# A two-layer mixture-of-experts kernel: combine weights carried in the gathered rows, result rows summed by adding DMAs

### What does this kernel compute?

```python
def _L0_ffn_ref(x, gate_w, w11, w33, w22, sw1, sw2, sw3):
    xf = x.reshape(-1, DIM)                # 1024 x 256
    w, idx = _gate(xf, gate_w)             # sigmoid, best 4 of 8 groups, best 6 of their experts, weights sum to 2.5
    c = jnp.zeros((T, E), xf.dtype).at[jnp.arange(T)[:, None], idx].add(w)
    g = jnp.einsum('td,eid->tei', xf, w11)
    u = jnp.einsum('td,eid->tei', xf, w33)
    act = jax.nn.silu(g) * u
    y = jnp.einsum('tei,te,edi->td', act, c, w22)
    shared = jax.nn.silu(xf @ sw1.T) * (xf @ sw3.T) @ sw2.T
    return (y + shared).reshape(x.shape)
...
def hbitlinear(x, w, bits):
    xh = fwht(x)
    xq = act_quant(xh, bits)
    wq = weight_quant(w)                   # ternary, scaled by the mean of |w|
    return jnp.einsum('bsh,oh->bso', xq, wq)
...
h = jnp.square(jax.nn.relu(hbitlinear(hidden_states, w_up, 8)))
out = hbitlinear(h, w_down, 8)
...
x = x + _L0_ffn_ref(_L0_cond_ref(x, itok_B_0_7, L0_cond_weights, fside_8xS_0), ...)
x = x + _L1_ffn_ref(_L1_cond_ref(x, itok_B_0_7, L1_cond_weights), L1_ffn_w_up, L1_ffn_w_down)
```

### What was edited?

Each row of the token table in DRAM becomes 288 values long: 256 of the token and its 32 combine weights (zero for experts not chosen). The weights are computed between the one-hot steps and stored into the table behind the expert loads, and the gathers wait for them. VectorE multiplies each result row by its weight while it copies it from PSUM; the diagonals, the sums on TensorE and the additions on VectorE are gone. The result rows are added straight into the layer's output tiles by accumulating indirect DMAs, six to a token tile, each behind the one before on the same tile, with the token tiles interleaved in groups of 3, 3 and 2. They wait for the stores up to the last expert tile that is used, rounded up to four steps, a number read at run time, not for all 40 steps. The last 16 tile places of the result table are first filled with zeros. GpSimd's gathers are written out without a loop, read their indices where they lie and have 8 buffers instead of 4; a buffer is free once its results are copied. The loop is unrolled by 8. The scales of the second layer's weights, their rounding and the conditioning matrices move into the loop. A result row's place becomes tile times 128 plus slot. Cut to its core:

```diff
 TILES_MAX = N * TOPK // P + E - 1
 TILES = -(-TILES_MAX // 8) * 8
-UNROLL = 4
+UNROLL = 8
+YR = 4
+GROUPED = ((0, 1, 2), (3, 4, 5), (6, 7))
+ROW = D + E
 STEPS = TILES // 2
...
                 load_experts(e)
             sp.wait_ge(rows_ready, NT)
-            sp.dma_start(xf_dram.rearrange("(i p) d -> p i d", p=P), rows).then_inc(xf_out, 16)
+            xf_tiles = xf_dram.rearrange("(i p) d -> p i d", p=P)
+            sp.dma_start(xf_tiles[:, :, 0:D], rows).then_inc(xf_out, 16)
             for e in range(W_FIRST, E, WCHUNK):
                 load_experts(e)
-
-            def store(s0, u, s):
-                sp.wait_ge(y_copied, s0 + (u + 1))
-                sp.dma_start(y_rows[:, s, :], yv[:, u, :]).then_inc(y_out[u], 16)
-
-            y_rows = y_dram.rearrange("(p s t) d -> p s (t d)", p=P, t=2)
+            sp.wait_ge(zeroed, 1)
+            sp.dma_start(y_dram.rearrange("(c p) d -> p c d", p=P)[:, TILES - 2 * UNROLL:, :],
+                         zeros[:, :].unsqueeze(1).broadcast_to([P, 2 * UNROLL, D])).then_inc(blank, 16)
+            sp.wait_ge(cw_ready, 1)
+            sp.dma_start(xf_tiles[:, :, D:ROW], scores[:, :, :]).then_inc(cw_out, 16)
+
+            y_rows = y_dram.rearrange("(s t p) d -> p s t d", p=P, t=2)
             for u in range(UNROLL):
-                store(0, u, u)
-            sp.dma_start(up_s, w_up).then_inc(wq_in, 16)
-            sp.dma_start(down_s, w_down).then_inc(wq_in, 16)
+                sp.wait_ge(y_copied, u + 1)
+                sp.dma_start(y_rows[:, u, :, :], yv[:, u % YR, :].rearrange("p (t d) -> p t d", t=2)).then_inc(y_out[u % YR], 16)
+                if u == 0:
+
+                    sp.wait_ge(sgu, SH)
+                    sp.dma_start(up_s, w_up).then_inc(wq_in, 16)
+                    sp.dma_start(down_s, w_down).then_inc(wq_in, 16)
+            sp.wait_ge(blank, 16)
             with sp.Fori(1, ROUNDS) as it:
                 for u in range(UNROLL):
                     sp.wait_ge(y_copied, it * UNROLL + (u + 1))
-                    sp.dma_start(y_rows[:, bass.ds(it * UNROLL + u, 1), :].rearrange("p a c -> p (a c)"), yv[:, u, :]
-                                 ).then_inc(y_out[u], 16)
+                    sp.dma_start(y_rows[:, bass.ds(it * UNROLL + u, 1), :, :].rearrange("p a t d -> p (a t) d"),
+                                 yv[:, u % YR, :].rearrange("p (t d) -> p t d", t=2)
+                                 ).then_inc(y_out[u % YR], 16)
             for i in range(NT):
                 sp.wait_ge(final_ready, i + 1)
...
-                pool.sem_inc(now_seen, 1)
-                for t in range(2):
-                    nc.gpsimd.indirect_dma_start(xg[:, u, t, :], None, xf_dram,
-                                                 bass.IndirectOffsetOnAxis(now[:, u, t:t + 1], 0)).then_inc(xg_in[u], 16)
+            def gather(s):
+
+                for t in range(tiles_in(s % UNROLL, s == STEPS - 1)):
+                    nc.gpsimd.indirect_dma_start(xg[:, s % UNROLL, t, :], None, xf_dram,
+                                                 bass.IndirectOffsetOnAxis(slot_token[:, 2 * s + t:2 * s + t + 1], 0)
+                                                 ).then_inc(xg_in[s % UNROLL], 16)
 
             pool.wait_ge(xf_out, 16)
+            pool.wait_ge(cw_out, 16)
             pool.wait_ge(slots_ready, 1)
-            for u in range(UNROLL):
-                gather(0, u)
-            with pool.Fori(1, ROUNDS) as it:
-                for u in range(UNROLL):
-
-                    pool.wait_ge(xa_psum, it * UNROLL + (u + 1 - UNROLL))
-                    gather(it * UNROLL, u)
-
+            for s in range(STEPS):
+                if s >= UNROLL:
+
+                    pool.wait_ge(y_copied, s + 1 - UNROLL)
+                gather(s)
+
+            def add_rows(i, k):
+
+                if k:
+                    pool.wait_ge(added[i], 16 * k)
+                nc.gpsimd.indirect_dma_start(X[:, i, :], None, y_dram,
+                                             bass.IndirectOffsetOnAxis(fetch[:, i, TOPK - 1 - k:TOPK - k], 0),
+                                             compute_op=ALU.add).then_inc(added[i], 16)
+
+            def add_groups():
+                for tiles in GROUPED:
+                    for k in range(TOPK):
+                        for i in tiles:
+                            add_rows(i, k)
+
+            pool.wait_ge(mark_ready, 1)
+            stored = pool.value_load(mark[0:1, 0:1], min_val=16, max_val=16 * STEPS // YR)
             pool.wait_ge(fetch_ready, 1)
-            for u in range(UNROLL):
-                pool.wait_ge(y_out[u], 16 * ROUNDS)
-            for i in range(NT):
-                for k in range(TOPK):
-                    nc.gpsimd.indirect_dma_start(yg[:, i, k, :], None, y_dram,
-                                                 bass.IndirectOffsetOnAxis(fetch[:, i, k:k + 1], 0)).then_inc(yg_in[i][k], 16)
+            pool.wait_ge(base_ready, NPAIR)
+            for u in range(YR):
+                pool.wait_ge(y_out[u], stored)
+            add_groups()
 
...
@@ -434,6 +452,8 @@
             pe.wait_ge(base_ready, NPAIR)
...
 
 
-            def sums(i):
-                if i >= 1:
-                    pe.wait_ge(x_ready, i)
-                pe.wait_ge(diag_w_ready, i + 1)
-                for k in range(TOPK):
-                    pe.wait_ge(yg_in[i][k], 16)
-                    mm = T.matmul(ps[:, 6, 0:D], diag_w[:, i, k, :], yg[:, i, k, :], start=(k == 0), stop=(k == TOPK - 1))
...
-
             def condition1(i):
-                pe.wait_ge(x_ready, i + 1)
+                pe.wait_ge(added[i], 16 * TOPK)
                 if i == 0:
...
@@ -510,11 +521,9 @@
                                   start=(a == 0), stop=(a == KU - 1))
                 mm.then_inc(d_psum, 1)
 
-            pe.wait_ge(w_abs_ready, 1)
-            T.matmul(ps[:, 5, 0:2], ones[:, :], w_abs[:, :], start=True, stop=True).then_inc(w_tot_psum, 1)
             pe.wait_ge(y_copied, STEPS)
             for j in range(NT + 4):
-                for step, lag in ((sums, 0), (down2, 4), (turn1, 1), (hadamard2, 2), (condition1, 0), (up, 1), (hadamard1, 0), (turn2, 3)):
+                for step, lag in ((down2, 4), (turn1, 1), (hadamard2, 2), (condition1, 0), (up, 1), (hadamard1, 0), (turn2, 3)):
                     if 0 <= j - lag < NT:
...
-            round_(STEPS - UNROLL, last=True)
-
-            def diagonals(i):
-                for k in range(TOPK):
...
+            def weigh():
+
+                link(V.tensor_tensor(scores[:, :, :], scores[:, :, :], chosen[:, :, :], ALU.mult))
+                link(V.tensor_reduce(wsum[:, :], scores[:, :, :], AX.X, ALU.add))
+                link(V.reciprocal(wrec[:, :], wsum[:, :]))
+                V.scalar_tensor_tensor(scores[:, :, :], scores[:, :, :], ROUTE_SCALE, bc(wrec[:, :], [2], [P, NT, E]),
+                                       ALU.mult, ALU.mult).then_inc(cw_ready, 1)
+                V.tensor_scalar(fetch[:, :, :], place8[:, :, :], 1.0, None, ALU.subtract).then_inc(fetch_ready, 1)
...
+            def marks():
+
+                link(V.tensor_scalar(mark_f[:, :], tiles_end[0:1, E - 1:E], 1.0 / UNROLL, 0.5 - 0.5 / UNROLL, ALU.mult, ALU.add))
+                link(V.tensor_scalar(mark_f[:, :], mark_f[:, :], MAGIC, MAGIC, ALU.add, ALU.subtract))
+                V.tensor_scalar(mark[:, :], mark_f[:, :], 16.0, None, ALU.mult).then_inc(mark_ready, 1)
...
             for i in range(NT):
                 one_hot(i)
                 if i in (1, 4):
                     sh_mul(3 + i // 4)
+                if i == 3:
+                    weigh()
             v.wait_ge(hot_used, NT)
             V.tensor_copy(slot_token[:, :], ps[:, 7, 160:160 + TILES]).then_inc(slots_ready, 1)
...
-
-            def match_places():
-                v.wait_ge(xf_out, 16)
-                each = [P, NT, TOPK, E]
-                V.tensor_tensor(match, bc(place8[:, :, 0:TOPK], [3], each), bc(place[:, :, :], [2], each), ALU.is_equal).then_inc(match_ready, 1)
...
-            def weigh_places():
-                v.wait_ge(match_ready, 1)
-                V.tensor_tensor(match, match, bc(scores[:, :, :], [2], [P, NT, TOPK, E]), ALU.mult).then_inc(match_ready, 1)
...
-            def place_weights():
-                v.wait_ge(match_ready, 2)
...
-            extras = [match_places, weigh_places, place_weights]
+            def weight_scales():
+                v.wait_ge(w_tot_psum, 1)
+                link(V.tensor_scalar(w_tot[:, :], ps[:, 5, 0:2], 1.0 / (UP * D), EPS, ALU.mult, ALU.max))
+                V.reciprocal(w_inv[:, :], w_tot[:, :]).then_inc(w_inv_ready, 1)
+                V.tensor_scalar(w_up_scaled[:, :], w_tot[:, 0:1], float(D) ** -0.5, None, ALU.mult)
+
+            def ternary():
+                v.wait_ge(w_t_ready, 1)
+                link(V.tensor_scalar(w_c, w_t, MAGIC, 1.0, ALU.subtract, ALU.min))
+                V.tensor_scalar(tern[:, :, :], w_c, -1.0, None, ALU.max).then_inc(tern_ready, 1)
+
```

(167 more changed lines are left out.)

2 lines of the change are left out of this document (removed).

### What does the profiler show before the change?

How to read it: one execution, slowest core, us unless ns; L and a number is a source line. 1 busy time by engine, 2 the same in 40 slices (tenths; PEclk the granted TensorE clock), 3 DMA queues, 4 the chain that set the end, 5 groups by cost and what they waited for, 6 DMA issues and landing times.

```text
span 284.2 us, 4936 instructions
## 1 busy us (share of the span) xinstructions
PE 237.5 (84%) x1552; PEld 198.3 (70%) x1553; DVE 138.0 (49%) x376; ACT 144.6 (51%) x298; POOL 137.3 (48%) x180
## 2 busy tenths in 40 slices
PE   0679699969789999999999987995389888999863
PEld 0367578958678999999988976774136756777651
DVE  0956785135633343343333431337931556777673
ACT  1143026175555656656666555543803667755443
POOL 2000000466666666666666666500777777776000
PEclk9999799999999999999999999999556999999997
DMA  7979995123475655545555569983133333344101
GB/s 220 402 289 355 397 401 214 39 74 112 146 235 176 189 165 160 187 155 159 158 168 172 157 141 108 108 186 114 57 92 111 104 101 105 117 131 119 34 18 55
DMA packets 19757, 45.71 MB, mean 161 GB/s; under 512 B 3488, under 2 KB 5536, under 8 KB 19616
## 3 DMA queue, kind: packets, MB, share of 16 engines
q1 hardware_dynamic: 13600, 28.76, 27.2%
q0 software_dynamic: 6144, 16.79, 26.2%
HBM read 32.95 MB, written 12.58 MB: 160 GB/s over the span
## 4 chain that ended last, share of the span: by engine, by line
POOL 38%; issue 29%; PE 14%; DVE 8%; DMA 6%; POOLq 2%; ACT 1%; SPq 1%; DVEq 0%
POOL xg_area L256 18%; POOL W L274 16%; POOL now L252 3%; PE ps L320 3%; DMA xg_area<-xf_rows,now 3%; PE ps L358 2%; DMA cond_w<-in_cond 2%; DVE cond_sel L688 1%; PE ps L312 1%; PE ps L495 1%; DMA W<-y_rows,fetch 1%; PE ps L405 1%; PE ps L332 1%; PE ps L328 1%; DMA y_rows<-y_area 1%
## 5 line engine op out<-in xcount | busy, mean ns | idle before, releaser
L256 POOL DMA_INDIRECT xg_area<-xf_rows,now x80 | 77.8, 972 | 43.7 <-POOL now L252 31.6
L405 PE MATMUL ps<-xgT_area,wt_area 128*128 128x128 f32 x632 | 77.1, 275 | 0.0
L405 PEld LDWEIGHTS ps<-xgT_area,wt_area 128*128 128x128 f32 x632 | 73.8, 192 | 0.1
L274 POOL DMA_INDIRECT W<-y_rows,fetch x48 | 48.3, 1007 | 31.0 <-DMA y_rows<-y_area 16.7
L816 DVE TENSOR_TENSOR h<-sg,ps 128x256 f32<-128x256 f32 (+1 forms) x40 | 16.7, 418 | 85.3 <-ACT sg L581 85.3
L577 ACT COPY xgT_area<-ps 128x512 f32<-128x512 f32 (+1 forms) x40 | 23.2, 581 | 46.5 <-PE ps L395 46.5
L565 ACT COPY wt_area<-W 128x512 f32 x79 | 45.1, 621 | 0.1
L414 PE MATMUL ps<-W,h 128*128 x158 | 40.7, 380 | 0.0
L450 PE MATMUL ps<-W 128*128 128x256 f32 x96 | 31.1, 451 | 10.4 <-DMA W<-y_rows,fetch 10.2
L395 PE MATMUL ps<-cst,xg_area 128*128 128x128 f32 x158 | 25.1, 281 | 10.3 <-DMA xg_area<-xf_rows,now 10.3
L450 PEld LDWEIGHTS ps<-W 128*128 128x128 f32 x96 | 18.6, 215 | 20.9 <-DMA W<-y_rows,fetch 13.5
(11 more groups left out here) (143 smaller groups left out, 275.7 us busy)
## 6 DMA issues: line engine op xcount, KB each, us to landing
W<-in_experts SPq DMA_DIRECT2D x8, 1536.0 KB, 15.1
y_rows<-y_area SPq DMA_DIRECT2D x40, 256.0 KB, 2.7
xg_area<-xf_rows,now POOLq DMA_INDIRECT x80, 3.3
X<-in_x SPq DMA_DIRECT2D x1, 1024.0 KB, 6.3
xf_rows<-rows_area SPq DMA_DIRECT2D x1, 1024.0 KB, 5.5
out<-X SPq DMA_DIRECT2D x8, 128.0 KB, 1.7
W<-in_experts SPq DMA_DIRECT2D x1, 768.0 KB, 7.4
W<-y_rows,fetch POOLq DMA_INDIRECT x48, 2.8
```

Of the source, the lines that this page charges most:

```text
L256: nc.gpsimd.indirect_dma_start(xg[:, u, t, :], None, xf_dram, bass.IndirectOffsetOnAxis(now[:, u, t:t + 1], 0)).then_inc(xg_in[u], 16)
L274: nc.gpsimd.indirect_dma_start(yg[:, i, k, :], None, y_dram, bass.IndirectOffsetOnAxis(fetch[:, i, k:k + 1], 0)).then_inc(yg_in[i][k], 16)
L405: mm = T.matmul(halfbank(2 + u % 2)[:, t, c * P:(c + 1) * P], w_now[:, u % 2, t, at:at + INTER], xgT[:, u % 2, t, k, :], start=(k == 0), s ...
```

### What were the times without the change?

| what | value |
|---|---|
| median of 3 timed executions | 285.62 us (283.94 to 286.01) |
| profiled execution: span | 284.2 us |
| busy PE / PEld | 237.5 us (84%) / 198.3 us (70%) |
| busy DVE / ACT / POOL | 138.0 us (49%) / 144.6 us (51%) / 137.3 us (48%) |
| chain that ended last | POOL 38%, issue 29%, PE 14%, DVE 8%, DMA 6% |
| mean granted clock of TensorE | 0.950 |

### Faster or slower?

The edit cost 6.4% of the run time.

The changed kernel takes 304.63 us (302.25 to 305.92, 4 runs), the kernel before on the same chip 285.81 us: 1.064 times as long, 95% interval 1.057 to 1.071. It is slower, and lies 20.6 us above the top of the forecast range (256 to 284). The profiled execution after has a span of 303.4 us.

What follows compares the result with a forecast made beforehand. TensorE paces the loop at about 2.95 us a step; fetching starts at 167 and takes 72 us, to 239. Adding 20.3 and 5, less 1, gives about 264; cooling may add 2 or 3. Forecast 267 us, between 256 and 284.

Steps and rivals of the forecast that it cites:

- the length of the fetching: Result fetches after the loop's stores: eighteen rounds of 4.0 us each, 72 us, last rows in at 239 instead of 263.9.
- three issues, 3.75: GpSimd's time to issue a round of three adding fetches, at a plain fetch's 1.25 us each, within the 4.0 us round.
- The strongest way to the slower side: Accumulating fetches land in 5 us or more, a round takes 5.7, end near 295; slower by over 1% had chance 0.11.
- the start at 167 us: First result fetch starts once 64 used tiles, 32 loop steps, are stored: near 167 us instead of 199.4.
- TensorE's idle 0.25 to 0.3 us: Expert loop: TensorE's wait for gathered rows per 3.2 us step disappears, steps take about 2.95, giving back some 10 us.
- the first store: Start of the expert loop's stores: moves from 68.2 us to about 72.
- four steps more as a case: A ninth round of used tiles, 36 loop steps instead of 32, gives an end at about 277 us.
- The loop ends earlier: End of the expert loop: near 187 us.
- the weight store holds the first gather back: Before the loop: zero store and weight store queue behind the expert loads, delaying the first gather by 2 to 4 us.
- the end grows: Tail after the last rows: 20.3 us before, plus about 5 for two tiles arriving at once, minus 1 for the sums.
- a cooled TensorE: TensorE cools between groups of token tiles, which may add 2 or 3 us.

### Why was the prediction wrong?

**The main cause.** The forecast was 267 us, the kernel took 304.63. In these traces an indirect DMA that adds into its destination holds GpSimd for 1.54 us, a plain one for 0.95. With 0.3 us between issues that is 1.84 us against 1.25, for 48 fetches one behind the other on one engine. The time from the first fetch to the last rows went from 64.5 us before to 91.6 us after, +27, and the start 13.9 us earlier could not pay for it. With the adding taken out of the changed kernel, and its order, start and destinations kept, that time was 64.5 us and the kernel took 277.77 us; with adding fetches put into the kernel before, where none waits for another, it was 93.7 us and the kernel took 317.65; with the adding fetches undone, the sums back on TensorE and everything else of the change kept, the kernel took 279.22 us. The kernel before took 287.52 us on the chip of these three runs.

**The step that failed first: the length of the fetching.** The prediction took a round (one fetch for each token tile of a group) to last 4.0 us, whether for three tiles or two: it asked how late an adding fetch lands and kept the plain fetch's GpSimd time, "three issues, 3.75". The landing was foreseen well enough. In the last group, two tiles, where the landing does end last, six rounds took 24.7 us (252.25 to 276.98) against 24 forecast; a fetch landed 3.8 us after its start (median). In the groups of three, GpSimd ends last instead: 3 x 1.84 = 5.5 us a round, and twelve rounds took 66.8 us (185.43 to 252.25) against 48. The 72 us of fetching were 91.6, short by 19.6 us, and 18.8 of these lie in the groups of three. The strongest way to the slower side was named as a late landing, 5 us or more, with rounds of 5.7; the rounds were nearly that long, for another reason.

The Trainium skill, in "DMA: Bandwidth & Descriptors", section "Anatomy of one DMA — SWDGE (gpsimd) path", calls the generation of descriptors a "small, variable" part of a DMA's time. No run here separates it from the rest of GpSimd's time, but that time as a whole is not small: 0.95 of the 2.8 us that a plain fetch takes to land, 1.54 of 3.8 for an adding one. It is this time plus 0.3 us, and not the landing, that spaces the 48 fetches.

**The second step: the start at 167 us.** The prediction had the fetches start at 167 us, behind the store of the 32nd of the loop's 40 steps. They started at 185.4, 18.4 us later. The number of used tiles was guessed at 64; GpSimd idled for 13.5 us behind its last gather until the store of the 36th step had landed, so the wait is for 36 steps, which only 65 to 72 used tiles ask for. Four steps of 3.09 are 12.4 us. A step takes 3.09 us and not 2.95: the prediction took TensorE's idle 0.25 to 0.3 us of a 3.2 us step as time to win, while TensorE's matmuls and transposes, laid end to end, fill all but 0.1 of it; over 31 steps that is 4.3 us. Some 4 us more went in the first eight steps (TensorE waited 1.87 us for a gather that took 8.2 us to land) and where ScalarE rounds the second layer's weights (2.37 us in the loop: the next step begins 4.8 us after the one before it); the first store at 70.3 instead of 72 gave nearly 2 back. The prediction itself gave four steps more as a case, at 277; with the fetching 19.6 us longer that case would have been about 297, and the longer steps and these 4 us make up about the rest.

The wait for the 36th step's store, in the timeline of GpSimd after (start, us, engine, line, operation [idle before <-releaser]), with that store's flight from the chain between:
```profile
170.21 1.71 POOL L263 DMA_INDIRECT xg_area<-xf_rows,slot_token  x1 [0.89 <-DVE y_area L832]
...
182.47 2.13 DMA y_rows<-y_area
...
185.43 1.57 POOL L280 DMA_INDIRECT X<-y_rows,fetch  x1 [13.50 <-DMA y_rows<-y_area]
```

**What was right.** The loop ends earlier (last store issued at 190.8 against 196.0; 187 was forecast), the weight store holds the first gather back (55.1 against 52.9, 2 us, with 2 to 4 forecast), and the end grows because the last two token tiles arrive together: 26.4 us against 20.3, with 24 to 25 forecast and 2 or 3 more for a cooled TensorE. The pass of the pipeline that the last but one tile (tile 6) opens, and the start of the next, which tile 7 opens:
```profile
277.02 1.23 PE L471 MATMUL ps<-cond_bd,X 128*128 128x128 f32 x4 [5.29 <-DMA X<-y_rows,fetch]
...
284.47 0.61 PE L471 MATMUL ps<-cond_bd,X 128*128 128x128 f32 x4
```
Tile 7's conditioning starts 7.45 us after tile 6's though its rows were due by about 279 (issued at 275.16, 3.8 to land): an extra pass. The same matmuls take 1.23 us in the first and 0.61 in the second: TensorE's granted clock was 0.50, the lower of its two levels, from 277 to 280 us, and 1.00 from 283 to 285. With the adding taken out of the changed kernel the clock was 1.00 in that pass and the pass took 6.0 us instead of 7.45, so the lower clock cost about 1.4 us there (an estimate from the two runs) and the rest is the extra pass itself.

**How the parts add up.** Forecast 264 before the allowance for the clock: 167 + 72 + 25. Measured 303.4: 185.4 + 91.6 + 26.4. Of the 39.4 us, 18.4 are the start, 19.6 the fetching and 1.4 the end. Had only the fetching been as forecast, the kernel would have ended at about 284, no better than before; had only the start been, at about 285. Each of the two misses alone was enough to take the whole gain away. Nor is the early start worth much without the adding: with plain fetches in the changed kernel, starting at 186.0 in the order of the adds (and with no sums made), the span is 275.9; with plain fetches starting at 193.8 without that order, and the sums on TensorE, it is 276.2. The 8 us of the earlier start went into a longer fetching (64.5 us against 62.05, with 6.9 us of waits among the fetches) and a longer end (25.4 against 20.35).

### What carries over to other kernels?

Before a DMA is given a second job, ask what the new form costs the engine that issues it, not only how late it lands: the stream of indirect DMAs ran at GpSimd's issue time here, 1.84 us adding against 1.25 plain. The sums that TensorE made in the shadow of the fetches cost little (the stretch took 62.05 us with them, and 48 plain fetches at 1.25 take 60 alone); folding them into the fetches loaded the engine that paced the stretch. An earlier start pays only as far as the end moves with it: the last two tiles, arriving together, gave part of the gain back in the pipeline behind.

### What did the runs show of the hardware?

An adding indirect DMA of 128 rows held GpSimd 1.54 us, with rows of 1024 or of 512 bytes alike, and 1.41 us with 64 rows, so most of it is fixed; a plain one of 128 rows held it 0.95. It landed 3.8 us after its start, a plain one 2.8 (medians of 48), in the changed kernel with and without the adding:
```profile
DMA to landing us min/median/max: 3.7/3.8/4.7
```
```profile
DMA to landing us min/median/max: 2.7/2.8/4.0
```
Why the adding form holds GpSimd longer is not shown. It is made of more packets: with the adding put into the kernel before, the profile's software_dynamic queue carried 10752 packets instead of 6144, 96 more for each of the 48 fetches, for the same bytes. But the packets alone do not give the time: with 64 rows an adding fetch had 64 packets fewer (7632 in all instead of 10704) and held GpSimd only 0.13 us less.

Since, as the Trainium skill says in "DMA: Bandwidth & Descriptors", section "SWDGE vs HWDGE vs iDMA", an accumulating DMA can be issued only from GpSimd, another engine cannot take part of the stream; no run here tried it.

With the sums gone, TensorE stood idle from the loop's end until the first token tile was complete at 217.0, and again between the groups:
```profile
217.04 1.19 PE L471 MATMUL ps<-cond_bd,X 128*128 128x128 f32 x4 [27.43 <-issue]
```
Stretches of the kernel after (busy time of PE, PEld, DVE, ACT and POOL with instruction counts, granted clock as a share of full speed, DMA share, GB/s):
```profile
195.00:205.00 10.00, 0.00 (x0) 0.00 (x0) 0.00 (x0) 0.00 (x0) 8.48 (x6) 0.50 0.55 74
...
225.00:235.00 10.00, 6.19 (x31) 5.09 (x30) 5.29 (x21) 4.23 (x8) 8.48 (x6) 0.79 0.51 72
...
245.00:255.00 10.00, 4.47 (x20) 3.81 (x20) 0.52 (x2) 1.60 (x3) 8.48 (x6) 0.50 0.53 71
...
265.00:277.00 12.00, 5.05 (x40) 3.99 (x39) 6.76 (x25) 4.15 (x8) 9.24 (x6) 0.86 0.49 83
277.00:285.00 8.00, 6.47 (x40) 5.51 (x41) 3.63 (x14) 3.89 (x7) 0.00 (x0) 0.78 0.11 16
285.00:295.00 10.00, 6.59 (x52) 5.18 (x51) 7.88 (x28) 6.36 (x11) 0.00 (x0) 0.95 0.09 29
```
The granted clock fell to 0.50, the 1.2 GHz level, behind the idle time, rose to the 2.4 GHz level for parts of the passes between and fell again behind each wait; the pass that the end waits for began at 0.50. With plain fetches and TensorE's sums between them (the changed kernel with the adding fetches undone) the clock was 1.00 over the last 20.35 us. The sums alone do not keep it up: with adding fetches put into the kernel before, where TensorE made the same sums but was idle for 29.4 of the 93.7 us of fetching (10.8 of 64.5 in the kernel before), the clock was 0.72 over the last 23.2 us. Keeping TensorE busy in the changed kernel was not tried.
